# Three cross attentions: heads as 32- and 64-row array tiles, a ring of eight PSUM banks, and a third context turned by the host

### What does this kernel compute?

```python
# b_: layer 0, first attention of the cross block; x against itself, 32 wide heads, masked after softmax
# d_: layer 0, second one; x against a 64-wide context, 32 wide heads
q = einsum('bsc,hcd->bhsd', ln(x), wq);  k = einsum('btc,hcd->bhtd', ln(y), wk);  v = einsum('btc,hcd->bhtd', ln(y), wv)
a = softmax(einsum('bhsd,bhtd->bhst', q, k) * D ** -0.5);  if causal: a = a * mask
x_out = x + einsum('bhst,bhtd->bhsd', a, v).reshape(...) @ li1_w + li1_b
# h_: layer 1; x against the context ctx_512 [32, 128, 64], 8 wide heads
qh, kh, vh = heads(x @ Wq + bq), heads(ctx @ Wk + bk), heads(ctx @ Wv + bv)
out = softmax(qh @ kh.T / sqrt(8)) @ vh;  x = layernorm(x + concat(out) @ Wo + bo)
```

### What does the change do?

Ring of eight banks: the buffers of scores, turned probabilities and sums serve as the ring before and after the groups. In b_ a head's rows come from 32 rows of the array instead of 128 with zeros, in d_ a pair's from 64. In d_ and h_ the scores of a group use the two 64-row halves by turns and write to different banks; in d_ the weighing uses the two 64-column halves by turns, and the sums are copied out each group (256 columns) instead of every second (512). In h_ the host lays out the context turned, two halves of the sequences above each other, which four DMAs of 256 KB load at the start of the phase, and the keys of the halves are made by turns. The code that placed b_'s weights among zeros is gone.

```diff
-    w.tile("h_wk", 128, t["L1_xattn_Wk"], rows=DC)
+    w.tile("h_wk", 128, t["L1_xattn_Wk_twice"])
...
     def bank(self, n):
-        return self.banks[n % 2]
+        return self.banks[n % len(self.banks)]
...
     def wait_free(self, pe, n):
...
-        need(pe, self.read[n % 2], n // 2)
+        need(pe, self.read[n % 2], n // 2 - len(self.banks) // 2 + 1)
...
     def wait_made(self, eng, n):
...
-    KP0 = KT0 + NB // PARTS
+    KP0 = KT0 + (0 if kind == "short" else NB // PARTS)
...
-        keysT = sb("keysT", [128, NB * 128])
+        keysT = None if kind == "short" else sb("keysT", [128, NB * 128])
+        turned = sb("turned", [128, NB // 2 * 128]) if kind == "short" else None
...
-        wk_rows = sb("wk_rows", [128, NH * DM]) if kind == "wide" else None
-        r0, r1, s0, s1, t0, t1, v0, v1 = g.banks([cfg.name + n for n in ("r0", "r1", "s0", "s1", "t0", "t1", "v0", "v1")], ctx)
-        p_s, p_t, p_v, p_y = [s0, s1], [t0, t1], [v0, v1], t0
-        ring = Ring(g, cfg.name + "ring", [r0, r1])
+        p_s = ctx.enter_context(nc.psum_tensor(cfg.name + "s", [128, 4, BANK], F32))
+        t0, t1, v0, v1 = g.banks([cfg.name + n for n in ("t0", "t1", "v0", "v1")], ctx)
+        p_t, p_v, p_y = [t0, t1], [v0, v1], t0
+        ring = Ring(g, cfg.name + "ring", [p_s[:, i, :] for i in range(4)] + [t0, t1, v0, v1])
...
-        wk_zero, wk_placed = sem("wk_zero"), sem("wk_placed")
-        SUM_GROUPS = 2 if kind == "paired" else 1
+        turned_loaded = [sem(f"turned_loaded{i}") for i in range(NB // PARTS // 2)] if kind == "short" else []
+        split = kind != "wide"
...
         def tile(n, k):
...
-            return (4 * (n // 2) + k, n % 2) if kind == "paired" else (2 * n + k // 2, k % 2)
+            return (2 * n + k % 2, k // 2) if split else (2 * n + k // 2, k % 2)
+        IN_TURN = (0, 2, 1, 3) if split else (0, 1, 2, 3)
+        def scores_of(n, k):
+            if split:
+                return p_s[:, 2 * (n % 2) + k // 2, k % 2 * 128:(k % 2 + 1) * 128]
+            return p_s[:, 2 * (n % 2) + 1, k * 128:(k + 1) * 128]
...
+        def keys_item(n):
+            i = n - KP0
+            return i % 2 * (NB // PARTS // 2) + i // 2
         def read_out(eng, n, copy, bias):
...
             if n < KP0:
-                if kind == "short":
-                    ins = copy(keysT[0:DC, n * BANK:(n + 1) * BANK], bank[0:DC, :])
-                else:
-                    ins = copy(keysT[:, n * BANK:(n + 1) * BANK], bank[:, :])
+                ins = copy(keysT[:, n * BANK:(n + 1) * BANK], bank[:, :])
             elif n < X0:
-                ins = bias(kT[:, (n - KP0) * BANK:(n - KP0 + 1) * BANK], bank[:, :], None, w("bk")[:, 0:1])
+                at = keys_item(n)
+                ins = bias(kT[:, at * BANK:(at + 1) * BANK], bank[:, :], None, w("bk")[:, 0:1])
             elif n < Q0:
                 if kind == "short":
...
             def _(sp):
+                if kind == "short":
+                    for i in range(NB // PARTS // 2):
+                        sp.dma_start(turned[:, i * BANK:(i + 1) * BANK], g.t["ctx_turned"][:, i * BANK:(i + 1) * BANK]).then_inc(turned_loaded[i], 16)
...
                 if cfg.awaited:
...
                 def project_keys(n):
-                    i = n - KP0
-                    ring.wait_read(pe, KT0 + i)
-                    return pe.matmul(ring.bank(n)[:, :], w("wk")[0:DC, :], keysT[0:DC, i * BANK:(i + 1) * BANK], start=True, stop=True)
+                    half, i = (n - KP0) % 2, (n - KP0) // 2
+                    r = slice(DC * half, DC * half + DC)
+                    if half == 0:
+                        pe.wait_ge(turned_loaded[i], 16)
+                    return pe.matmul(ring.bank(n)[:, :], w("wk")[r, :], turned[r, i * BANK:(i + 1) * BANK], start=True, stop=True)
...
                 def transpose_x(n):
                     for k in range(BB):
...
                     if kind == "wide":
...
-                        pe.wait_ge(wk_placed, 4)
-                        return pe.matmul(ring.bank(n)[:, :], wk_rows[:, item * DM:(item + 1) * DM], qT[:, c * TOK:(c + 1) * TOK], start=True, stop=True)
+                        r = slice(item % 4 * 32, item % 4 * 32 + 32)
+                        return pe.matmul(ring.bank(n)[:, :], w("wk")[r, c * DM:(c + 1) * DM], qT[r, c * TOK:(c + 1) * TOK], start=True, stop=True)
...
-                    return pe.matmul(ring.bank(n)[:, :], w("wk")[:, item * 128:(item + 1) * 128], qT[:, c * TOK:(c + 1) * TOK], start=True, stop=True)
+                    r = slice(item % 2 * 64, item % 2 * 64 + 64)
+                    return pe.matmul(ring.bank(n)[:, :], w("wk")[r, item * 128:(item + 1) * 128], qT[r, c * TOK:(c + 1) * TOK], start=True, stop=True)
...
                 for n in range(O0):
...
                 def score(n):
...
-                    for k in range(4):
+                    for k in IN_TURN:
...
-                        to = p_s[n % 2][:, k * 128:(k + 1) * 128]
-                        if kind == "paired":
-                            r = slice(64 * half, 64 * half + 64)
-                            ins = pe.matmul(to, qk[r, b * 128:(b + 1) * 128], keysT[r, b * 128:(b + 1) * 128], start=True, stop=True)
-                        else:
-                            ins = pe.matmul(to, qk[:, (2 * b + half) * 128:(2 * b + half + 1) * 128], kT[:, b * 128:(b + 1) * 128], start=True, stop=True)
-                    ins.then_inc(s_done, 1)
+                        r = slice(64 * half, 64 * half + 64) if split else slice(0, 128)
+                        of_rows = b if kind == "paired" else 2 * b + half
+                        ins = pe.matmul(scores_of(n, k), qk[r, of_rows * 128:(of_rows + 1) * 128], kT[r, b * 128:(b + 1) * 128], start=True, stop=True)
+                        if k % 2:
+                            ins.then_inc(s_done, 1)
...
                 def transpose_probs(n):
...
                 def weigh(n):
...
-                    need(pe, sum_ready, n // SUM_GROUPS - 1)
-                    bank = p_v[n // SUM_GROUPS % 2]
+                    need(pe, sum_ready, n - 1)
+                    bank = p_v[n % 2]
                     if kind == "wide":
                         for k in (0, 1):
...
                     else:
-                        for k in range(4):
+                        for k in IN_TURN:
...
-                            first = k * 128 if kind == "paired" else k // 2 * 128
+                            first = k % 2 * 128
...
                     if 0 <= n - LAG - 1:
...
-                pe.wait_ge(sum_ready, GROUPS // SUM_GROUPS)
+                pe.wait_ge(sum_ready, GROUPS)
                 for c in range(OC):
...
                     for k in range(4):
-                        ins = act.activation(probs[:, n % RING, k * 128:(k + 1) * 128], p_s[n % 2][:, k * 128:(k + 1) * 128], ACT.Exp,
+                        ins = act.activation(probs[:, n % RING, k * 128:(k + 1) * 128], scores_of(n, k), ACT.Exp,
...
                 def sums_out(n):
-                    if n % SUM_GROUPS == SUM_GROUPS - 1:
-                        act.wait_ge(v_done, n + 1)
-                        i, width = n // SUM_GROUPS, 2 * SUM_GROUPS * sum_width
-                        act.activation(sumT[:, i * width:(i + 1) * width], p_v[i % 2][:, 0:width], ACT.Copy).then_inc(sum_ready, 1)
+                    act.wait_ge(v_done, n + 1)
+                    width = 2 * sum_width
+                    act.activation(sumT[:, n * width:(n + 1) * width], p_v[n % 2][:, 0:width], ACT.Copy).then_inc(sum_ready, 1)
...
                 for n in range(0, O0, 2):
...
                 def shifts(n):
-                    dve.wait_ge(s_done, n + 1)
-                    dve.tensor_reduce(max_neg[:, n % 2, :], p_s[n % 2][:, :].rearrange("p (h k) -> p h k", k=128), X_AXIS, ALU.max, negate=True).then_inc(max_ready, 1)
+                    dve.wait_ge(s_done, 2 * (n + 1))
+                    if split:
+                        scores = p_s[:, 2 * (n % 2):2 * (n % 2) + 2, 0:256].rearrange("p a (h k) -> p a h k", k=128)
+                        most = max_neg[:, n % 2, :].rearrange("p (a h) -> p a h", a=2)
+                    else:
+                        scores, most = p_s[:, 2 * (n % 2) + 1, :].rearrange("p (h k) -> p h k", k=128), max_neg[:, n % 2, :]
+                    dve.tensor_reduce(most, scores, X_AXIS, ALU.max, negate=True).then_inc(max_ready, 1)
...
-                if kind == "wide":
-                    pool.memset(wk_rows[:, :], 0.0).then_inc(wk_zero, 1)
-                    pool.wait_ge(wk_zero, 1)
-                    for j in range(4):
-                        rows = slice(32 * j, 32 * j + 32)
-                        pool.tensor_copy(wk_rows[rows, :].rearrange("p (c j n) -> p j c n", j=4, n=DM)[:, j],
-                                         w("wk")[rows, :].rearrange("p (c n) -> p c n", n=DM)).then_inc(wk_placed, 1)
-                        pool.wait_ge(wk_placed, j + 1)
...
                 for n in range(GROUPS):
...
```

(4 more changed lines are left out.)

### What does the profiler show before the change?

One profiled execution on the slowest core, in us unless ns is written; L12 is line 12 of the kernel. 1 busy time (PEld: TensorE's weight loads), 2 busy tenths in 40 slices (PEclk: granted clock), 3 DMA queues, 4 the chain that ended last, 5 costly groups with the idle time before them and its releaser, 6 DMA issues. The chain is left out here.

```text
span 1600.5 us, 60589 instructions; the slowest of 8 cores (1579.0 to 1600.5 us)
## 1 busy us (share of the span) xinstructions
PE 1439.5 (90%) x23188; PEld 1147.3 (72%) x23188; DVE 1051.1 (66%) x2984; ACT 1088.9 (68%) x5234; POOL 1044.9 (65%) x1543
## 2 busy tenths in 40 slices
PE   5789999999999999999999999995695996988693
PEld 4678888888888888888888888883383574878462
DVE  4677777777777777777777777773462342334455
ACT  3788888888888888888888888883271442323363
POOL 1468888888888888898888989898142122332130
PEclk8999999999999999999999999997897786898896
DMA  7000000000000000000000000001205300000000
GB/s 187 12 9 7 15 9 10 15 6 15 10 11 13 7 15 10 11 14 8 13 10 11 13 12 7 8 7 30 65 1 167 114 1 0 1 1 2 1 1 7
DMA packets 34127, 34.21 MB, mean 21 GB/s; under 512 B 6768, under 2 KB 29232, under 8 KB 33328
## 3 DMA queue, kind: packets, MB, share of 16 engines
q1 hardware_dynamic: 33840, 30.33, 7.1%
HBM read 25.86 MB, written 0.26 MB: 16 GB/s over the span
## 5 line engine op out<-in xcount | busy, mean ns | idle before, releaser
L561 ACT ACTIVATE room<-a_s,a_shift 128x129 f32<-128x129 f32 (+1 forms) x2048 | 679.6, 363 | 182.1 <-DVE a_shift L671 173.8
L516 POOL TENSOR_TENSOR room<-room,a_rden 128x516 f32<-128x516 f32 (+1 forms) x512 | 415.9, 833 | 147.0 <-DVE a_rden L677 144.6
L561 ACT ACTIVATION_READ_ACCUMULATOR room<-a_s,a_shift 128x1 f32 x2048 | 465.2, 227 | 0.0
L670 DVE TENSOR_REDUCE a_shift<-a_s 128x2 f32<-128x258 f32 x512 | 215.5, 421 | 141.9 <-PE a_s L851 137.8
L851 PE MATMUL a_s<-a_keys_queries 64*64 64x128 f32 (+1 forms) x8192 | 224.0, 248 | 0.0
L644 DVE TENSOR_TENSOR a_keys_queries<-a_work,a_bq 128x512 f32<-128x512 f32 x254 | 175.6, 691 | 56.4 <-PE a_work L787 53.3
L526 POOL TENSOR_TENSOR a_oT_l<-room,a_oT_h 128x256 fp32r<-128x256 f32 x256 | 186.5, 728 | 20.5
L851 PEld LDWEIGHTS a_s<-a_keys_queries 64*64 64x64 f32 x8192 | 195.4, 135 | 0.0
L787 PE MATMUL a_work<-a_xT_h,a_wq_h 128*128 128x256 f32 x508 | 163.2, 321 | 8.6 <-issue 8.6
L894 PE MATMUL a_po<-room,a_v 128*64 128x256 f32 x1024 | 167.0, 404 | 0.0
L684 DVE COPY room<-a_pt 128x512 f32<-128x512 f32 (+1 forms) x257 | 163.7, 637 | 2.1 <-PE a_pt L884 2.0
(11 more groups left out here) (447 smaller groups left out, 3152.7 us busy)
## 6 DMA issues: line engine op xcount, KB each, us to landing
a_early_v<-a_v SPq DMA_DIRECT2D x64, 64.0 KB, 2.1
a_xT_raw<-x_turned SPq DMA_DIRECT2D x16, 128.0 KB, 2.3
a_x<-x SPq DMA_DIRECT2D x16, 128.0 KB, 2.5
w_f_w<-L_ffn_w1T SPq DMA_DIRECT2D x1, 2048.0 KB, 10.2
w_f_w<-L_ffn_w3T SPq DMA_DIRECT2D x1, 2048.0 KB, 15.7
w_g_keys<-L_attn_keys SPq DMA_DIRECT2D x1, 2048.0 KB, 11.1
nx_all<-L_attn_WqT SPq DMA_DIRECT2D x1, 1536.0 KB, 12.3
room<-L_xattn_a_li_w SPq DMA_DIRECT2D x5, 256.0 KB, 7.0
```

Of the source, the lines that this page charges most:

```text
L516: ins = pool.tensor_tensor(tiles, tiles, rden[:, u % 2, seg:seg + 4].rearrange("p (h a) -> p h a", a=1).broadcast_to([128, 4, width]), ALU ...
L561: ins = act.activation(probs[:, u % P_RING, to:to + width], s[:, first:first + width], ACT.Exp, bias=shift[:, par, seg:seg + 1], accum_out ...
L670: dve.tensor_reduce(shift[:, par, at:at + 2], score_tiles(u, r, LATE_SINK, L_W), X_AXIS, ALU.max, negate=True)
```

### How fast was the old version?

| window (us) | what runs | PE busy | DVE busy | ACT busy | PEclk |
|---|---|---|---|---|---|
| 1136.0 to 1158.8 | b_: last turned keys, queries, rows | 20.77 | 8.30 | 7.35 | 1.00 |
| 1158.8 to 1197.0 | b_: 16 groups | 35.53 | 25.18 | 30.77 | 1.00 |
| 1249.5 to 1260.0 | d_: rows | 9.72 | 2.77 | 4.12 | 0.81 |
| 1260.0 to 1316.0 | d_: 16 groups | 53.64 | 25.27 | 28.15 | 0.74 |
| 1495.8 to 1503.8 | h_: keys from the turned context | 8.00 | 3.02 | 2.75 | 1.00 |
| 1503.8 to 1512.6 | h_: x, queries, rows | 2.42 | 6.51 | 6.05 | 0.84 |
| 1512.6 to 1551.3 | h_: 16 groups | 36.18 | 25.07 | 28.39 | 0.95 |

### Did it help?

New time over old: 0.9763, so faster.

The changed kernel takes 1567.09 us (median of four, 1564.13 to 1570.02) against 1603.64 us of the kernel before (again a median of four, with one run more than at the start): ratio 0.9763, 95% interval 0.9736 to 0.9791. The forecast was 1565 us. Executions in which the cores of one die took over 1% longer at a lower clock are left out of every comparison.

What follows compares the result with a forecast made beforehand. The phases were taken as a serial path, d_'s groups as bound by TensorE and b_'s new rows by VectorE; 21 + 9.5 + 9 = 39.5 us less gave about 1565 us, 1554 to 1582 in 8 of 10 cases.

Steps and rivals of the forecast that it cites:

- d_'s groups: 16 groups of d_, bound by TensorE: from 3.16 to about 2.15 us each, 1.0 us x 16, 16 us less.
- ScalarE as next bound: In d_'s groups: 2.15 us a group is still above what ScalarE needs, about 1.8 us; the range covers its pace being reached.
- b_'s rows: Rows of b_, one run of matmuls of 15.34 us: VectorE's eight read-outs become the bound, about 7 us, 8 us less.
- h_'s keys: Start of h_: context turning (6.3 us) goes, key matmuls (8 us) halve, DMA wait of about 3 us and cold clock come: 5 us less.
- h_'s groups: Groups of h_: they lose most of the 0.34 us wait, 4 us less.

### Why was the prediction right, and where it missed?

**Main cause.** In d_, the second of the three attentions, each group of four score tiles had used one half of TensorE's array only. With both halves in each group, the tiles of its scores run side by side, and so do those of its weighing. On the profiled chip a group went from 3.16 to 2.12 us at 0.81 of the clock, and d_'s 16 groups from 57.6 to 38.5 us. With one half a group again, and so the sums copied out every second group, the kernel took 1567.4 us against about 1552.5 us of the changed one on the same chip (1553.81 and 1551.23; a third execution, 1565.82, had two cores at a lower clock). That is some 15 of the 40 us gained there. The second cause is the rows of b_, the first attention, 10 us; then come the keys of h_, the third, and d_'s rows, 4 to 5 us each.

**The total: partly luck.** The forecast was 39.5 us off the time, the measured median fell by 36.6. On core 3, b_ and d_ together gave 34.3 us where 30.5 were forecast, h_ gave 6 instead of 9, and 4 came back in the experts, which the forecast did not have. The misses cancel in part.

**d_'s groups: right a group, 3 us too small in all.** The forecast took the weighing of h_, 0.59 us at the full clock where the two halves were already mixed, scaled it to 0.73 at 0.8 of the clock, and took the same for the scores; 2.15 us a group were expected, 2.12 came. It counted 1.0 us for each of 16 groups; 19 us came: what the groups take beyond their steady pace, which the forecast left as it was, fell from 7.0 to 4.6 us. It had thought of the four tiles as alternating. That is not needed: with the halves in the order 0, 0, 1, 1 the scores take 0.65 us and a group 1.83 at the full clock, the same as by turns; with one half only, though still with two banks, 1.09 and 2.69. In the Trainium skill, "TensorEngine Tiling (Array Packing)", section "Key Properties", says that different tiles can load weights and multiply in parallel. The trace agrees: 0.65 us instead of 1.09 for the same eight score matmuls. The Trainium skill's "TensorE: Matmul & The Clock Gate", Part 3, adds that weight loads for another row group are pulled ahead of matmuls in flight but that matmuls keep their order. The trace does not bear the order out. In one half alone eight starts spread over 0.9 us, some 0.13 us apart; at that pace ordered starts in the order 0, 0, 1, 1 would spread over nearly 0.8 us (an estimate), and they took 0.5. The measurement decides, as far as the trace's starts are those of the array.

**ScalarE as next bound: right.** Where the clock was full a group took 1.82 us and ScalarE had no wait for the shift left, close to the 1.8 us that the forecast had for it. Its instructions follow each other almost without a gap there, so a still faster TensorE should gain little; no run tests that.

**b_'s rows: direction right, 2 us too small.** The forecast was 8 us, from 15.3 to about 7, with four heads side by side and VectorE's eight read-outs as the bound. From the first matmul of the rows to the scores core 3 took 6.1 us instead of 16.1. So both ends of the term were off by about 1 us: VectorE's copies followed each other by 0.6 us, and the old rows also had a wait of 0.8 us behind them. The queries ahead of them hardly changed, 5.3 to 5.2 us. The small tiles need the ring: with them and two banks only, a pair of rows took 1.90 us as in the kernel before, then 2.85 at a lower clock, and the kernel 1583.7 us, 29 us more. The ring with the old matmuls was not run. The Trainium skill's "TensorEngine Tiling (Array Packing)" says in "PSUM Bottleneck" that copies out may become the bound after a fourfold speedup; the trace agrees, as VectorE copied back to back here, one each 0.6 us.

**h_'s keys: right.** The forecast had the turning of the context gone, the key matmuls halved, and a wait for the first load of about 3 us and a cold clock in their place, 5 us less in all. 14.0 us became 6.1 plus 3.5 of added wait, 4.4 us less. With the context turned on TensorE again this part took 12.1 us and the kernel 3 us more.

**h_'s groups: 4 us forecast, 1.5 came.** Here a term was mis-sized: the forecast let every group lose its wait and had no lower clock for them. The steady group did fall from 2.11 to 1.82 us, worth 4.6 us over 16. But in the first groups the granted clock was 0.51 from 1476.8 to 1490.8 us, eight score matmuls lasted 1.23 us instead of 0.71, and groups took up to 3.25 us. The old kernel started its groups at 0.51 too, behind the same 5.64 us without TensorE work, but was back at 1.00 after 4 us instead of 14. So that pause alone does not explain it. With the context turned on TensorE again, which takes away the wait for the load and puts 12.1 us of TensorE work without a gap there, the first groups still had 0.50 for 12 us. What is left and differs is the first scores themselves: 2.08 us of work and then 1.67 without, where the old ones had 3.75 and then 0.82. No run isolates that, so the cause stays open.

**What the forecast left out.** It took all phases outside the three attentions as unchanged. On the profiled chip six of the eight cores of the changed kernel had 0.81 of the clock from d_ into the experts. The experts took 97.3 us with 0.82 granted, instead of 93.3 with 0.87: they start 32 us earlier and the stretch ends only some 12 us earlier, so 55 us of them lie in it instead of 35. Two other cores had 0.81 in b_, whose groups took 46.3 us instead of 40.0. On another chip a core without such a stretch took 91.4 us for the experts in both kernels, and gained 44.1 us in all, 2.6 of them ahead of the changed phases. So the 4 us are a clock that fell on another phase, not a cost that the change brings at any clock; whether shorter phases move it there, or chance, was not settled, as a run in which TensorE stood still for 23 us between d_ and the phases up to the experts had no such stretch. The Trainium skill's "TensorE: Matmul & The Clock Gate", Part 1, names a limiter that takes a whole die to 13/16 (0.812). The level agrees; in the kernel before, cores 0 and 1 kept 1.00 from 1280 to 1310 us while 2 and 3 of the same die had 0.81, so here it was not the whole die.

### What carries over to other kernels?

Where a matmul uses half the array's rows or columns, look at which half the neighbouring matmuls use: put both halves into each group (here the order inside did not matter) and count the start-to-start times, not the busy times. Small tiles ahead of a read-out need free banks: four tiles side by side paid with eight banks, and with two they paid nothing and TensorE lost the full clock too; numbers between were not run. Look at the granted clock of every core before pricing a phase: a stretch at 0.81 came at other times in other executions, and cost a core about 17 us in one. And look at what a change does to the clock just behind a pause: h_'s first groups stayed at the lower level for 14 us instead of 4, which took back 3 of the 4.6 us.

### Not expected of the hardware

- The order of tiles in a group did not matter: 0.65 us for eight score matmuls in the order 0, 0, 1, 1, and 0.64 by turns.
- Waiting for banks cost a second time, by the clock: with two banks, b_'s rows went from 1.90 to 2.85 us a pair in the same loop, with 0.64 granted over it.
- 0.81 of the clock for two cores of a die alone: from 1395 to 1410 us cores 6 and 7 had 0.81 and cores 4 and 5 had 1.00; they ended 14 and 17 us behind core 0 (1603.5 and 1606.5 against 1589.3 us).
- The same 5.64 us without TensorE work was followed by 4 us at 0.51 in the old kernel and by 14 us in the new one.
